# Gated linear attention states on (head, value) partitions with a loop over keys

## The edit

The states now lie with (head, value) on the 128 partitions, and the round is one key (8 keys). The gate then needs no matmul, V and Q are made once a group, K once a key, and the sum over keys is a matmul with the identity that accumulates in PSUM. The query of (head, key) has to stand on all 8 value partitions of its head: Q is stored to DRAM and read back by 8 DMAs a group, each of 256 KB, with each row read for 8 partitions. The product with the query moves from VectorE to GpSimd. The carry is read from the state kept in SBUF. The loops are unrolled; wq and wv shrink from 128x1024 to 128x128, and pick and fold are dropped. LH = 16 and LD = 8. Of the removed lines of gla_states, which the listing above has, the diff shows the first alone.

```diff
-def gla_states(nc, name, XN, GT, OT, wq, wk, wv, pick, fold):
...
+def gla_states(nc, name, XN, GT, OT, wq, wk, wv, eye, q_dram):
+    PAIRS = GROUPS * LD
+    AHEAD = 3
     with ExitStack() as stack:
         m = Space(nc, name, stack)
+        v_sb = m.sb("v", [P, 2, GRP])
+        q_sb = m.sb("q", [P, 2, GRP])
+        qr = m.sb("qr", [P, 2, LD, GRP])
+        kv = m.sb("kv", [P, 3, GRP])
+        st = m.sb("st", [P, 2, LD, GRP])
+        y = m.sb("y", [P, 4, GRP])
+        V, Q = m.ps("V"), m.ps("Q")
+        K = [m.ps(f"K{k}") for k in range(4)]
         out = [m.ps(f"out{s}") for s in range(2)]
+        v_done, q_done, k_done, sum_done = (m.sem(n) for n in "v_done q_done k_done sum_done".split())
+        v_copied, q_copied, o_copied = (m.sem(n) for n in "v_copied q_copied o_copied".split())
+        kv_done, st_done, y_done = (m.sem(n) for n in "kv_done st_done y_done".split())
+        q_stored, q_spread = ([m.sem(f"{n}{s}") for s in range(2)] for n in ("q_stored", "q_spread"))
 
         with nc.Block() as block:
             @block.tensor
             def _(eng):
+                def query(g):
+                    if g:
+                        eng.wait_ge(q_copied, g)
+                    nc.tensor.matmul(Q[:], wq[:], at_group(XN, g), start=True, stop=True).then_inc(q_done, 1)
+                def value(g):
+                    if g:
+                        eng.wait_ge(v_copied, g)
+                    nc.tensor.matmul(V[:], wv[:], at_group(XN, g), start=True, stop=True).then_inc(v_done, 1)
+                def key(j):
+                    g, k = divmod(j, LD)
+                    if j >= 4:
+                        eng.wait_ge(kv_done, j - 3)
+                    nc.tensor.matmul(K[j % 4][:], wk[:, k * P:(k + 1) * P], at_group(XN, g), start=True, stop=True).then_inc(k_done, 1)
+                def sum_keys(j):
+                    g, k = divmod(j, LD)
+                    eng.wait_ge(y_done, j + 1)
+                    if k == 0 and g >= 2:
+                        eng.wait_ge(o_copied, g - 1)
+                    nc.tensor.matmul(out[g % 2][:], eye[:], y[:, j % 4], start=(k == 0), stop=(k == LD - 1)).then_inc(sum_done, 1)
+                query(0)
+                value(0)
+                query(1)
+                for j in range(AHEAD):
+                    key(j)
+                for j in range(PAIRS):
+                    g, k = divmod(j, LD)
+                    if j + AHEAD < PAIRS:
+                        key(j + AHEAD)
+                    if k == 2 and g + 2 < GROUPS:
+                        query(g + 2)
+                    if k == 3 and g + 1 < GROUPS:
+                        value(g + 1)
+                    sum_keys(j)
 
             @block.scalar
             def _(eng):
+                def copy_query(g):
+                    eng.wait_ge(q_done, g + 1)
+                    if g >= 2:
+                        eng.wait_ge(q_stored[g % 2], g // 2 * 16)
+                    nc.scalar.activation(q_sb[:, g % 2], Q[:], ACT.Copy).then_inc(q_copied, 1)
+                def copy_value(g):
+                    eng.wait_ge(v_done, g + 1)
+                    if g >= 2:
+                        eng.wait_ge(kv_done, (g - 1) * LD)
+                    nc.scalar.activation(v_sb[:, g % 2], V[:], ACT.Copy).then_inc(v_copied, 1)
+                copy_query(0)
+                copy_value(0)
+                copy_query(1)
+                for g in range(GROUPS):
+                    if g + 2 < GROUPS:
+                        copy_query(g + 2)
+                    if g + 1 < GROUPS:
+                        copy_value(g + 1)
+                    eng.wait_ge(sum_done, (g + 1) * LD)
+                    nc.scalar.activation(at_group(OT, g), out[g % 2][:], ACT.Copy).then_inc(o_copied, 1)
+            @block.sync
+            def _(eng):
+                def spread(g):
+                    eng.wait_ge(q_stored[g % 2], (g // 2 + 1) * 16)
+                    if g >= 2:
+                        eng.wait_ge(y_done, (g - 1) * LD)
+                    for k in range(LD):
+                        heads = q_dram[:, k, g * GRP:(g + 1) * GRP]
+                        eng.dma_start(qr[:, g % 2, k], heads.unsqueeze(1).to_broadcast([LH, LD, GRP])).then_inc(q_spread[g % 2], 16)
+                for g in range(GROUPS):
+                    eng.wait_ge(q_copied, g + 1)
+                    eng.dma_start(q_dram[:, :, g * GRP:(g + 1) * GRP], q_sb[:, g % 2]).then_inc(q_stored[g % 2], 16)
+                    if g:
+                        spread(g - 1)
+                spread(GROUPS - 1)
 
             @block.vector
             def _(eng):
+                def update(j):
+                    g, k = divmod(j, LD)
+                    eng.wait_ge(k_done, j + 1)
+                    if k == 0:
+                        eng.wait_ge(v_copied, g + 1)
+                    if j >= 3:
+                        eng.wait_ge(st_done, j - 2)
+                    nc.vector.tensor_tensor(kv[:, j % 3], K[j % 4][:], v_sb[:, g % 2], ALU.mult).then_inc(kv_done, 1)
+                def scan(j):
+                    g, k = divmod(j, LD)
+                    eng.wait_ge(kv_done, j + 1)
+                    if g >= 2:
+                        eng.wait_ge(y_done, j - 2 * LD + 1)
+                    if g % 2:
+                        eng.wait_ge(st_done, j - LD + 1)
+                    before = st[:, 0, k, GRP - 1:GRP] if g % 2 else 0.0
+                    nc.vector.tensor_tensor_scan(st[:, g % 2, k], at_group(GT, g), kv[:, j % 3], before, ALU.mult, ALU.add).then_inc(st_done, 1)
+                update(0)
+                for j in range(PAIRS):
+                    if j + 1 < PAIRS:
+                        update(j + 1)
+                    scan(j)
+            @block.gpsimd
+            def _(eng):
+                for j in range(PAIRS):
+                    g, k = divmod(j, LD)
+                    eng.wait_ge(st_done, j + 1)
+                    if k == 0:
+                        eng.wait_ge(q_spread[g % 2], (g // 2 + 1) * LD * 16)
+                    if j >= 4:
+                        eng.wait_ge(sum_done, j - 3)
+                    nc.gpsimd.tensor_tensor(y[:, j % 4], st[:, g % 2, k], qr[:, g % 2, k], ALU.mult).then_inc(y_done, 1)
...
-        shapes = {"gk1": 16, "gb": 1, "wq": 1024, "wk": 1024, "wv": 1024, "pick": 1024, "fold": 1024, "wg": P, "wo": P, "gamma": 1, "beta": 1}
+        shapes = {"gk1": 16, "gb": 1, "wq": P, "wk": 1024, "wv": P, "wg": P, "wo": P, "gamma": 1, "beta": 1}
+        q_dram = nc.dram_tensor("gla_q", [LH, LD, TOK], F32).ap()
-        gla_states(nc, "l3s_", XN, GT, OT, t["wq"], t["wk"], t["wv"], t["pick"], t["fold"])
+        gla_states(nc, "l3s_", XN, GT, OT, t["wq"], t["wk"], t["wv"], c["eye"], q_dram)
+    key_of = (np.arange(P) // 8 * 8 + np.arange(8)[:, None]).reshape(-1)
-        "gla_gk1": l3("Wgk1"), "gla_gk2": l3("Wgk2"), "gla_gb": l3("bgk2")[:, None], "gla_wq": l3("Wq")[:, head * 8 + key], "gla_wk": l3("Wk")[:, head * 8 + key],
-        "gla_wv": l3("Wv")[:, head * 8 + value], "gla_wg": l3("Wg"), "gla_wo": l3("Wout"), "gla_gamma": l3("gamma")[:, None], "gla_beta": l3("beta")[:, None],
+        "gla_gk1": l3("Wgk1"), "gla_gk2": l3("Wgk2"), "gla_gb": l3("bgk2")[:, None], "gla_wq": l3("Wq"), "gla_wk": l3("Wk")[:, key_of],
+        "gla_wv": l3("Wv"), "gla_wg": l3("Wg"), "gla_wo": l3("Wout"), "gla_gamma": l3("gamma")[:, None], "gla_beta": l3("beta")[:, None],
```

More of the change, by code:

```diff
@@ L1801 @@
 STATES = GH * GD * GD
-RT = STATES // P
 def gla_gates(nc, name, XN, GT, w1, w2, bias):
@@ L1876, in _ @@
                 lanes(eng, GROUPS, 2, body)
-def gla_states(nc, name, XN, GT, OT, wq, wk, wv, pick, fold):
+def gla_states(nc, name, XN, GT, OT, wq, wk, wv, eye, q_dram):
+    PAIRS = GROUPS * LD
+    AHEAD = 3
     with ExitStack() as stack:
         m = Space(nc, name, stack)
[L1884 to L1889, removed]
-        out = [m.ps(f"out{s}") for s in range(2)]
[L1891 to L1901, removed]
+        v_sb = m.sb("v", [P, 2, GRP])
[6 more added lines that the diff above has]
+        K = [m.ps(f"K{k}") for k in range(4)]
+        out = [m.ps(f"out{s}") for s in range(2)]
+        v_done, q_done, k_done, sum_done = (m.sem(n) for n in "v_done q_done k_done sum_done".split())
+        v_copied, q_copied, o_copied = (m.sem(n) for n in "v_copied q_copied o_copied".split())
+        kv_done, st_done, y_done = (m.sem(n) for n in "kv_done st_done y_done".split())
+        q_stored, q_spread = ([m.sem(f"{n}{s}") for s in range(2)] for n in ("q_stored", "q_spread"))
         with nc.Block() as block:
@@ L1905, in _ @@
             def _(eng):
[L1906 to L1927, removed]
@@ L1928, in _ @@
-                halves(eng, body)
+                def query(g):
[11 more added lines that the diff above has]
+                    nc.tensor.matmul(K[j % 4][:], wk[:, k * P:(k + 1) * P], at_group(XN, g), start=True, stop=True).then_inc(k_done, 1)
@@ L1930, in _ @@
             @block.scalar
             def _(eng):
```

(5 more changed lines are left out.)

## The program it belongs to

```python
def _L3_attn_ref(x, Wq, Wk, Wv, Wg, Wgk1, Wgk2, bgk2, gamma, beta, Wout):
    ...
    NH = 16
    HD = HID // NH      # 128 // 16 = 8
    ...
    def step(state, inp):
        qt, kt, vt, gt = inp
        gate = jnp.exp(gt)
        state = state * gate[..., None] + vt[..., None] * kt[..., None, :]
        out_t = jnp.einsum('bhvk,bhk->bhv', state, qt)
        return (state, out_t)
    state0 = jnp.zeros((Bb, H, Dh, Dh), dtype=x.dtype)
    _, outs = jax.lax.scan(step, state0, (qT, kT, vT, gT))
    ...
```

## The kernel as it stood

| what | us |
|---|---|
| time, median of 3 (6380.46 to 6383.3) | 6380.48 |
| span of the profiled execution | 6373.1 |
| stage of the states, first matmul to end of the last copy | 284 |
| in it: TensorE matmul passes, 128 records each of K, V, G, Q and the fold | 592 ns one |
| in it: VectorE product k x v, x64 | 44.3 |
| in it: VectorE scans, x32 without and x32 with carry | 39.1 + 41.0 |
| in it: VectorE carry copies, x64 | 9.8 |
| in it: VectorE product with q, x64 | 44.3 |
| in it: ScalarE copies of K, x64 | 38.2 |
| GpSimd in the last 543 us, which hold the stage | 0.0 |
| granted TensorE clock, 5960 to 6205 us | 1.00 |
| transfers of other stages: 256 KB store to DRAM, to landing | 2.3 |
| 512 KB load of 4 parts (ctx), to landing | 5.3 |
| 2048 KB store of the output, to landing | 6.3 |

### One profiled run, no edit

The page is one execution under the profiler, slowest core; times in us unless marked ns, Lnnn a source line. Parts: engine busy times, 40 slices in busy tenths (PEclk is TensorE's granted clock), DMA queues, the critical chain, the costliest instruction groups (busy, mean ns, idle before and its releaser), DMA issues. The chain is left out here.

```text
span 6373.1 us, 86017 instructions
## 1 busy us (share of the span) xinstructions
PE 5100.8 (80%) x25843; PEld 3025.0 (47%) x25843; DVE 3096.2 (49%) x6165; ACT 2177.1 (34%) x3399; POOL 1894.4 (30%) x1796
## 2 busy tenths in 40 slices
PE   5999999999999856999999999899972221663996
PEld 2888888888888532111111111166640011551342
DVE  4555555555555564555555555321137660224662
ACT  4444444443444314333333333233332210222114
POOL 1666666666666214000000000000004317444000
PEclk7999999999999977999999999889985556995997
DMA  1000000000000002000000000000000002661000
GB/s 39 1 1 1 1 1 1 1 1 1 1 1 1 1 13 85 15 13 15 13 15 13 15 13 15 25 1 0 0 3 0 0 14 58 188 178 43 0 0 17
DMA packets 139988, 127.96 MB, mean 20 GB/s; under 512 B 24648, under 2 KB 123505, under 8 KB 139249
## 3 DMA queue, kind: packets, MB, share of 16 engines
q1 hardware_dynamic: 127488, 105.66, 5.8%
q0 software_dynamic: 8192, 12.63, 1.0%
q10 hardware_dynamic: 4080, 6.31, 0.3%
HBM read 100.84 MB, written 23.69 MB: 20 GB/s over the span
## 5 line engine op out<-in xcount | busy, mean ns | idle before, releaser
L1414 PE MATMUL l1h_O<-l1h_pt,l1h_vs 128*9 128x512 f32 x2048 | 1007.6, 594 | 26.6 <-ACT l1h_pt L1466 26.6
L1476 DVE TENSOR_REDUCE l1h_mx<-l1h_first 128x1 f32<-128x512 f32 x1024 | 690.0, 689 | 488.0 <-PE l1h_first L1391 487.2
L1466 ACT ACTIVATE l1h_pt<-l1h_second 128x1024 f32<-128x1024 f32 x512 | 517.0, 1022 | 978.1 <-PE l1h_second L1424 978.1
L780 POOL TENSOR_TENSOR l0s_Al<-l0s_An,l0e_level 128x512 f32<-128x512 f32 x448 | 576.3, 1304 | 170.0 <-DVE l0s_An L666 122.3
L683 DVE TENSOR_TENSOR l0s_W<-l0s_B,net_eye 128x512 f32<-128x512 f32 x384 | 262.1, 689 | 620.1 <-PE l0s_B L426 620.1
L1377 POOL COPY l1h_vs<-l_Vh 128x72 f32 (+1 forms) x64 | 15.5, 243 | 1526.5 <-PE l1h_O L1414 1526.4
L1391 PE MATMUL l1h_first<-l1h_ks,l1h_qs 72*128 72x512 bf16 x1024 | 399.1, 390 | 21.0 <-DMA l1h_ks<-attn_k 19.5
L426 PEld LDWEIGHTS l0s_B<-l0s_U,l0s_Al 128*128 128x128 f32 x3072 | 372.2, 192 | 80.8 <-issue 80.1
L605 ACT ACTIVATE l0s_U<-l0s_C 128x512 f32<-128x512 f32 x384 | 229.3, 597 | 485.5 <-PE l0s_C L426 485.5
L1391 PEld LDWEIGHTS l1h_first<-l1h_ks,l1h_qs 72*128 72x128 bf16 x1024 | 98.1, 96 | 615.1 <-DVE l1h_mx L1476 495.2
L426 PE MATMUL l0s_B<-l0s_U,l0s_Al 128*128 128x128 f32 x3072 | 374.6, 275 | 0.8 <-DVE l0s_U L683 0.8
(11 more groups left out here) (545 smaller groups left out, 8909.9 us busy)
## 6 DMA issues: line engine op xcount, KB each, us to landing
l2e_w<-in_sparse_w SPq DMA_DIRECT2D x256, 128.0 KB, 2.3
l2e_wo<-in_sparse_wo SPq DMA_DIRECT2D x128, 128.0 KB, 2.9
l1h_qs<-attn_q SPq DMA_DIRECT2D x192, 48.0 KB
l1h_ks<-attn_k SPq DMA_DIRECT2D x192, 48.0 KB
sparse_y<-l2e_y SPq DMA_DIRECT2D x128, 64.0 KB, 1.9
attn_k<-l1p_part SPq DMA_DIRECT2D x40, 128.0 KB, 2.3
attn_q<-l1p_part SPq DMA_DIRECT2D x24, 128.0 KB, 2.3
net_XT<-in_xT SPq DMA_DIRECT2D x1, 2048.0 KB
```

The source lines that it names most:

```text
L780: nc.gpsimd.tensor_tensor(Al[l % 2][:, hs[j], :], An[s][:, hs[j], :], over_heads(masks["level"][:, l * P:(l + 1) * P], 4), ALU.mult).then_ ...
L1414: last = nc.tensor.matmul(O[0:VW, half], vs[s][:, t * VW:(t + 1) * VW], pt[:, t % 2, half * GRP:(half + 1) * GRP], start=(t == 0), stop=(t ...
L1466: nc.scalar.activation(pt[:, t % 2].rearrange("p (a b) -> p a b", a=2), second[t % 2][:], ACT.Exp, scale=float(AD) ** -0.5).then_inc(*b_ac ...
L1476: nc.vector.tensor_reduce(mx[:, u // 2, u % 2:u % 2 + 1], first[u % BANKS][:], AX, ALU.max).then_inc(*a_dve.does(f"m{u}"))
```

## A guess before measuring

VectorE, closely followed by TensorE, was to set the stage's pace: 20 + 60 x 2.0 + 3 = 144 us as written, plus 5 for misses, 149 us, 135 less. Kernel 6246 us, range 6230 to 6285.

## On the chip

Faster: a run takes 1.7% less time than it did.

| | before | after |
|---|---|---|
| time, median us | 6380.66 (6380.46 to 6383.3, 4 runs) | 6271.56 (6268.98 to 6273.84, 4 runs) |
| ratio to the kernel before | 1 | 0.9827, 95% interval 0.9813 to 0.9841 |
| span of the profiled execution, us | 6373.1 | 6270.0 |
| stage of the states, us | 5918.7 to 6202.6: 283.9 | 5921.8 to 6097.1: 175.2 |

The kernel became 109 us faster, and the stage is 108.7 us shorter. The profiled spans differ by 103 us, because 3.1 us are added ahead of the stage and 2.4 us behind it. That 109 and 108.7 agree so closely is in part chance: the two profiled executions differ by 5.5 us less than their stages. Behind the stage, the first matmul of the next one (the mean, two passes) takes 2.05 us in place of 1.10. The granted clock is 0.50 there (6092.6 to 6101 us), the lower of TensorE's two levels, 1.2 GHz.

A forecast was written before the change was run, and what follows sets the result against it.

The forecast's parts named there:

- TensorE is the limit before, VectorE has slack: Stage of gated states, old kernel: five TensorE matmuls of 0.86 us fill each 4.29 us step; VectorE has slack, GpSimd idle.
- TensorE needs 2.25 x 0.86 = 1.93 us a key after: Changed key loop: TensorE keeps K, the sum and an eighth of V and of Q, 1.93 us per key.
- VectorE needs 2.0 us a key, and GpSimd's product of 1.3 us runs beside it: Changed key loop: VectorE's product (0.69), scan (1.28 or less) and gaps take 2.0 us; GpSimd's query product takes 1.30.
- 60 x 2.0 us: Stage sum: the keys left after the 20 us start, each at VectorE's pace of 2.0 us.
- 20 + 120 + 3: Stage sum: 20 us start, 60 keys at 2.0 us, 3 us for the end; the prediction wrote 144 us.
- a rival, VectorE and GpSimd slow each other at SBUF, 3.3 us a key, 6317 us: Changed key loop: milder rival, the two engines slow each other, 3.3 us a key, kernel 6317 us; no separate chance given.
- the start, 20 us until the fifth key: Stage start: query goes through DRAM, first product with it some 15 us in, fifth key at about 20 us.
- later spreads just fit, 5 us for misses: Later groups: query spreads of 9 us have 10 to 11 us, so just fit; 5 us added for misses.
- the smaller weights give nothing: Ahead of the stage: the four smaller or dropped weights hide under the norm stage, gain nothing.
- The rival of reads at an eighth of the rate: Query spreads: groups wait some 60 us, stage about 490 us, kernel 6587 us; only chance given is slower overall, 0.02.

## Review

### Why the prediction was right in the way and too hopeful in the size

**The main cause of the measured outcome.** The kernel before ran the stage at TensorE's pace, five fp32 matmuls of 0.86 us in a round of 4.29 us, 40 of them in a group of 512 tokens. The change needs 18 in a group, so TensorE stopped being the limit, and a key takes 2.42 us, the pace of VectorE's scan and GpSimd's product taking turns. The stage went from 283.9 to 175.2 us, which is the kernel's 109 us (6380.7 to 6271.6). The forecast was 6246 us: 135 us of gain, of which four fifths came. Leaving only the gate's matmul out of the kernel before shortened its round to 3.44 us and the kernel to a ratio of 0.993 (0.991 to 0.995). Putting the query product back on VectorE in the changed kernel left the ratio at 0.984 (0.982 to 0.985) against 0.983 (0.981 to 0.984), so the gain isn't GpSimd's.

**Step: TensorE is the limit before, VectorE has slack.** Right: without the gate's matmul a round took four matmuls' time, 3.44 us in place of 4.29.

**Step: TensorE needs 2.25 x 0.86 = 1.93 us a key after.** Right: with GpSimd's product cut to 64 tokens and the spreads early, a group took 15.45 us, 1.93 us a key, with TensorE as the limit.

**Step: VectorE needs 2.0 us a key, and GpSimd's product of 1.3 us runs beside it.** This is the step that failed. The overlap of scan and product was priced at nothing. The term 60 x 2.0 us was 60 x 2.42: 25 of the 26 us by which the stage's 149 fell short of 175.2. The other errors nearly cancel: the start 1.9 and late spreads and the end 5.1 us more than forecast, against the 5 us set aside for misses and 1 us of the sum itself, as 20 + 120 + 3 is 143 and not 144. The price of the instructions was not at fault: with GpSimd's product cut to 64 tokens, product and scan took VectorE 1.72 to 1.77 us a key, less than forecast. But the changed scan reads gate and product k x v from SBUF, where before the gate came from PSUM, and such a scan and GpSimd's product hold each other up. In the changed kernel a scan that began 0.42 us after a product of 1.27 us took 1.92 us in place of 1.22. It goes the other way too: a product that began 0.42 us after a scan took 1.91 us in place of 1.27, and that scan its usual 1.27. With the gate in PSUM and GpSimd's product whole, scans were back at 1.21 to 1.28 us, products at 1.27, and the kernel's ratio at 0.979 (0.977 to 0.980).

The trace of the kernel before already had such a case, in its first layer. Two products on VectorE with both operands in SBUF take 3.47 us beside two GpSimd products,

```profile
1035.36 2.94 POOL L780 TENSOR_TENSOR l0s_Al<-l0s_An,l0e_level 128x512 f32<-128x512 f32 x2
1035.38 3.47 DVE L722 TENSOR_TENSOR l0s_o<-l0s_o,l0s_ro 128x512 f32<-128x512 f32 x2
```

and 1.29 us the last time that they run, with GpSimd idle:

```profile
2143.50 1.29 DVE L722 TENSOR_TENSOR l0s_o<-l0s_o,l0s_ro 128x512 f32<-128x512 f32 x2 [1.75 <-POOL l0s_ro L803]
```

The mean of these 64 products is 1725 ns, against 691 for the product k x v of the same size with one operand in PSUM.

The Trainium skill, "SBUF — State Buffer", section "Who interferes with whom", says that a VectorE instruction with two SBUF inputs contends with a GpSimd instruction that reads SBUF, that the port pair the two share is an exclusive lock, and that a VectorE instruction with at most one SBUF input (and in none of its two-port modes) does not contend. The runs agree: scans behind a product took 1.92 us with both operands in SBUF and 1.21 to 1.28 with the gate in PSUM, and the product ahead of them 1.27 in both. The page speaks of waiting, not of sharing; by the trace the scan's 0.85 us of overlap made it 0.70 longer, so its recorded time is not quite its own plus the whole overlap.

**Step: a rival, VectorE and GpSimd slow each other at SBUF, 3.3 us a key, 6317 us.** The mechanism was the true one, but its size was too large: 3.3 is VectorE's 2.0 and GpSimd's 1.3 in a row, with all of VectorE's work excluded. The product k x v reads K from PSUM and overlaps GpSimd's product freely (0.66 us at 6056.33, beside a product from 6056.49 on); only the scan takes turns with it.

**Step: the start, 20 us until the fifth key.** Measured 21.9. The first product with a query came at 16.8 us in place of 15. The spread took 10.3 us from first issue to the first product, against 9.3; the eight issues alone take 5.1 us. It was also issued late, 6.5 us into the stage, because the code puts the second group's store ahead of it; issued right behind its own store it began at 4.7 us, and the fifth key at 20.8.

**Step: later spreads just fit, 5 us for misses.** Three of them were late and cost 1.5 us in all over an undisturbed pace; issuing the spreads earlier took the stage to 172.7 us and left the ratio at 0.983. Of the remainder of 5.1 us (175.2 less 21.9, 60 x 2.42 and 3 for the end) 2.5 lie at the end: 5.5 us from the last scan's end at 6091.5 us in place of 3. There the product before the last took 2.15 us, and the four passes of the last two sums took 3.78 us at a granted clock of 0.50. About 1 us is not placed. That the fit of the spreads was so near cost little only because the exclusion had made the group long: with the short product, spreads issued early saved 9.4 us of stage. That is luck, as one wait hid the other.

**Step: the smaller weights give nothing.** Ahead of the stage the profiled execution is 3.1 us later, not earlier, so nothing of a gain is seen there.

**The rival of reads at an eighth of the rate** didn't come about: the first product stood 10.3 to 10.9 us after a spread of 2 MB was first issued.

### What to carry to other kernels

When work moves to GpSimd beside a busy VectorE, list where each operand of VectorE's long instructions lies. A scan or product with both operands in SBUF took turns with GpSimd's product here; with one of them in PSUM it did not, and one matmul a group that puts the gate into PSUM was worth 24 us of stage against early spreads alone. Look for the pair in the trace that you have: an operation that takes far longer in one stage than in another, beside a busy GpSimd, is a row to price with. After a large saving on the limiting engine, price the next two limits together: a wait that is hidden by one (the spreads) comes out when that one goes.

### What the runs showed of the hardware that was not expected

- The exclusion above, in both orders: a scan goes from 1.22 to 1.92 us behind a product, a product from 1.27 to 1.91 and 2.15 us behind a scan.
- Records of neighbouring VectorE instructions overlap: product 0.67 and scan 1.22 us recurred every 1.72 us, so a sum of durations with a gap added (2.0) was too high.
- After a late spread TensorE's clock fell for a moment. TensorE waited 1.93 us for GpSimd and began a sum at 5960.75 us; the K matmul at 5961.71 then took 1.81 us in place of 1.02. The granted clock had gone from 1.00 to 0.53, about the lower of its two levels (1.2 and 2.4 GHz). From 6020 to 6040 us, where TensorE waits 0.44 us a key, it stayed at 1.00.

```profile
5960.00:5961.70 1.70, 0.95 (x2) 0.49 (x3) 1.70 (x2) 0.00 (x0) 1.70 (x2) 1.00 0.00 0
5961.70:5964.00 2.30, 2.30 (x4) 0.86 (x3) 0.52 (x2) 0.00 (x0) 2.30 (x2) 0.53 0.00 0
6020.00:6040.00 20.00, 17.66 (x39) 6.50 (x37) 20.00 (x19) 1.79 (x3) 10.61 (x9) 1.00 0.40 118
```

These are windows of the changed kernel: stretch and length in us, busy us of TensorE's matmuls, weight loads, VectorE, ScalarE and GpSimd, then granted clock, DMA share and GB/s. In the third window VectorE is busy for all of the 20 us while TensorE is busy for 17.7: the limit had moved.
